# Layer normalization on transposed x, with centring and variances as TensorE products, at the start of a graph layer

**Trace summary.** One profiled execution on the slowest core, in us unless ns is written; L12 is line 12 of the kernel. 1 busy time (PEld: TensorE's weight loads), 2 busy tenths in 40 slices (PEclk: granted clock), 3 DMA queues, 4 the chain that ended last, 5 costly groups with the idle time before them and its releaser, 6 DMA issues.

```text
span 819.1 us, 11697 instructions
## 1 busy us (share of the span) xinstructions
PE 608.0 (74%) x4836; PEld 469.5 (57%) x4836; DVE 527.4 (64%) x552; ACT 135.3 (17%) x181; POOL 68.0 (8%) x62
## 2 busy tenths in 40 slices
PE   0344546456575959697969696979898989999893
PEld 0234435244454748485848485767676666788672
DVE  1783884355555869887988899899999960100213
ACT  3704933333322020101010000000000000000102
POOL 0122010000000000100010101010101010111300
PEclk9999557759595959697969696989897989999997
DMA  9999999999999999999999899999999999999995
GB/s 370 422 421 421 419 390 398 421 419 420 391 419 420 420 416 417 397 403 415 420 394 412 358 403 384 400 420 410 418 421 420 419 419 422 418 420 421 421 419 205
DMA packets 50564, 332.31 MB, mean 406 GB/s; under 512 B 5456, under 2 KB 5712, under 8 KB 14416
## 3 DMA queue, kind: packets, MB, share of 16 engines
q1 hardware_dynamic: 50224, 331.37, 98.4%
q10 hardware_dynamic: 288, 0.20, 0.1%
HBM read 329.45 MB, written 2.10 MB: 405 GB/s over the span
## 4 chain that ended last, share of the span: by engine, by line
issue 36%; PE 25%; DVE 21%; DMA 12%; POOL 4%; ACT 1%; DVEq 0%; ACTq 0%; POOLq 0%; SPq 0%
PE acc L517 22%; DVE racc L669 16%; DMA tiles<-adjt_dram 11%; POOL tiles L466 2%; DMA tiles<-consts_dram 1%; POOL dinv L470 1%; PE dps L535 1%; PE dps L544 1%; POOL y L474 1%; DVE rs L681 1%; DVE tiles L709 1%; DVE tiles L700 1%; DVE tiles L702 0%; PE acc L562 0%; ACT tiles L611 0%
## 5 line engine op out<-in xcount | busy, mean ns | idle before, releaser
L517 PE MATMUL acc<-tiles,y 128*64 128x256 f32 x4096 | 494.6, 403 | 42.3 <-POOL y L474 21.8
L669 DVE TENSOR_TENSOR racc<-racc,tiles 128x1024 f32<-128x1024 f32 x340 | 418.4, 1231 | 61.6 <-DMA tiles<-adjt_dram 41.4
L517 PEld LDWEIGHTS acc<-tiles,y 128*64 128x64 f32 x4096 | 357.1, 146 | 159.5 <-issue 53.3
L626 ACT ACTIVATE tiles<-tiles 128x2048 f32<-128x2048 f32 (+3 forms) x68 | 105.5, 1553 | 249.9 <-DMA tiles<-adj_dram 249.9
L529 PE MATMUL dps<-cst,tiles 128*128 128x1 f32 x256 | 49.8, 324 | 73.8 <-DMA tiles<-adjt_dram 73.8
L529 PEld LDWEIGHTS dps<-cst,tiles 128*128 128x128 f32 x256 | 48.7, 293 | 80.8 <-DMA tiles<-adjt_dram 80.8
L729 DVE TENSOR_TENSOR tiles<-acc,rs 128x256 f32<-128x256 f32 x16 | 6.7, 416 | 109.5 <-PE acc L517 109.5
L470 POOL TENSOR_TENSOR dinv<-deg,power 128x4 f32<-128x4 f32 x16 | 22.8, 1423 | 548.7 <-DVE deg L690 354.6
L535 PE MATMUL dps<-cst,rs 128*128 128x1 f32 x128 | 29.8, 354 | 26.0 <-DVE rs L681 25.9
L664 DVE TENSOR_TENSOR racc<-tiles 128x1024 f32<-128x1024 f32 x16 | 19.6, 1225 | 40.3 <-DMA tiles<-adjt_dram 39.9
L535 PEld LDWEIGHTS dps<-cst,rs 128*128 128x128 f32 x128 | 28.6, 329 | 27.2 <-DVE rs L681 27.2
(11 more groups left out here) (41 smaller groups left out, 150.6 us busy)
## 6 DMA issues: line engine op xcount, KB each, us to landing
tiles<-adjt_dram SPq DMA_DIRECT2D x239, 1024.0 KB, 15.4
tiles<-adj_dram SPq DMA_DIRECT2D x45, 1024.0 KB, 16.8
tiles<-adjt_dram SPq DMA_DIRECT2D x34, 512.0 KB, 15.4
tiles<-adj_dram SPq DMA_DIRECT2D x12, 768.0 KB, 15.1
tiles<-xn_dram SPq DMA_DIRECT2D x1, 2048.0 KB, 8.1
tiles<-xt_dram SPq DMA_DIRECT2D x2, 1024.0 KB, 24.3
out_dram<-tiles SPq DMA_DIRECT2D x4, 256.0 KB, 2.6
out_dram<-tiles SPq DMA_DIRECT2D x2, 512.0 KB, 2.7
```

The source lines that it names most:

```text
L517: mm = nc.tensor.matmul(row[F * h:F * (h + 1), :], y[:, RB * u["c"] + k, :], tile(ld)[:, k, HALF * h:HALF * (h + 1)], start=opens and k == ...
L626: last = nc.scalar.activation(piece(ld)[:, r], piece(ld)[:, r], ACT.Copy, accum_out=farpart[:, g % 2, k + r, at:at + 1])
L669: nc.vector.tensor_tensor(racc[:], racc[:], tile(ld)[:, 2 * a:2 * a + 2], ALU.add).then_inc(summed, 1)
```

**Timings so far.**

| what | value |
|---|---|
| time, median of 3 runs (lowest to highest) | 813.78 us (813.12 to 816.15) |
| the profiled execution: its time, its span | 820.92 us, 819.1 us |
| TensorE / its weight loads | 608.0 us (74%) / 469.5 us (57%) |
| VectorE | 527.4 us (64%) |
| ScalarE / GpSimd | 135.3 us (17%) / 68.0 us (8%) |
| moved by DMA | 332.31 MB, mean 406 GB/s |
| chain of waits | issue 36%, PE 25%, DVE 21%, DMA 12%, POOL 4% |

**Reference program.**

```python
h = jnp.maximum(_layernorm(x, axis=-1), 0.0)          # (x - mean) / sqrt(var + 1e-5), over the 64 features
# _L0_gnn_ref(h, W, b, gamma, beta, adj):
A = adj with 1.0 added on the diagonal
d = jax.lax.rsqrt(A.sum(axis=1))
A_hat = d[:, None] * A * d[None, :]
out = A_hat @ (h @ W + b)
out = (out - out.mean(axis=0)) * jax.lax.rsqrt(out.var(axis=0) + BN_EPS) * gamma + beta
return x + leaky_relu(out, 0.01)
```

**Patch.** x comes transposed from the host (features in partitions, two halves of a chunk stacked). TensorE multiplies it by a centring matrix (I - 1/64 in two blocks); ScalarE squares the centred values out of PSUM and VectorE applies relu out of PSUM; TensorE forms the variances as products of the squares with a column of 1/64, and h W without the factor 1/sqrt(var), which VectorE applies to the product in place of to h, in front of the bias. The transposes and ScalarE's copy of them are gone. TensorE does all eight chunks ahead of its other work; VectorE and ScalarE begin chunk t at step int(1.5 t), and VectorE's second part stands three steps behind. The constants take a slot of their own, so four slots are kept until the normalization is over, and the model's assumed time for that goes from 80 to 55.

```diff
-LN_BANKS = (5, 6)
+LN_BANKS = (4, 5, 6)
-PACE = 3
+LN_STEP, LN_BEHIND = 1.5, 3
-X_SLOTS, SCRATCH_SLOT = (SLOTS - 3, SLOTS - 2), SLOTS - 1
+CONST_SLOT, X_SLOTS, SCRATCH_SLOT = SLOTS - 4, (SLOTS - 3, SLOTS - 2), SLOTS - 1
...
-    for s in (*X_SLOTS, SCRATCH_SLOT):
-        free_at[s] = 80.0
+    for s in (CONST_SLOT, *X_SLOTS, SCRATCH_SLOT):
+        free_at[s] = 55.0
...
-    now = dict(pe=0.0, dve=15.0, act=15.0, load=6.0)
+    now = dict(pe=0.0, dve=10.0, act=10.0, load=6.0)
...
+        def norm_at(n):
+            return next((t for t in range(CH) if int(LN_STEP * t) == n), None)
...
         def _(pool):
+            for t in range(CH):
+                pool.wait_ge(var_ready, t + 1)
+                if t >= 1:
+                    pool.wait_ge(normed, t)
+                nc.gpsimd.tensor_tensor(rstd, var, power[:], ALU.pow).then_inc(rstd_ready, 1)
             for step in steps:
-                t = prologue(step["n"], 1)
-                if t is not None:
-                    pool.wait_ge(var_ready, t + 1)
-                    nc.gpsimd.tensor_tensor(rstd, var, power[:], ALU.pow).then_inc(rstd_ready, 1)
...
-            def h_transposed(t):
-                pe.wait_ge(h_ready, t + 1)
+            def centred(t):
                 if t >= 1:
-                    pe.wait_ge(ht_ready, t)
+                    pe.wait_ge(relu_ready, t)
+                nc.tensor.matmul(xc_t[:], centre, xs[:, t], start=True, stop=True).then_inc(xc_mm, 1)
+
+            def h_product(t):
+                pe.wait_ge(sq_ready, t + 1)
+                if t >= 1:
+                    pe.wait_ge(var_ready, t)
                 for r in range(RB):
-                    mm = nc.tensor.transpose(h_tp[:, P * r:P * (r + 1)],
-                                             xc[:, 2 * r:2 * r + 2, :].rearrange("p b f -> p (b f)"), ident)
-                mm.then_inc(ht_tp, 1)
-
-            def h_product(t):
-                pe.wait_ge(ht_ready, t + 1)
+                    mm = nc.tensor.matmul(var_mm[:, 2 * r:2 * (r + 1)], sq[:, t % 2, P * r:P * (r + 1)], average,
+                                          start=True, stop=True)
+                mm.then_inc(var_in, 1)
+                pe.wait_ge(relu_ready, t + 1)
                 if t >= 1:
-                    pe.wait_ge(x_ready, t)
+                    pe.wait_ge(normed, t)
                 for r in range(RB):
-                    mm = nc.tensor.matmul(h_mm[:, P * r:P * (r + 1)], h_t[:, P * r:P * (r + 1)], w2,
+                    mm = nc.tensor.matmul(h_mm[:, P * r:P * (r + 1)], h_t[:, t % 2, P * r:P * (r + 1)], w2,
                                           start=True, stop=True)
                 mm.then_inc(x_mm, 1)
...
+            centred(0)
+            for t in range(CH):
+                if t + 1 < CH:
+                    centred(t + 1)
+                h_product(t)
...
         def _(act):
-                t = prologue(step["n"], 0)
+                t = norm_at(step["n"])
                 if t is not None:
-                    act.wait_ge(xc_ready, t + 1)
-                    nc.scalar.activation(sq, xc, ACT.Square).then_inc(sq_ready, 1)
-                t = prologue(step["n"], 3)
-                if t is not None:
-                    act.wait_ge(ht_tp, t + 1)
-                    if t >= 1:
-                        act.wait_ge(x_mm, t)
-                    nc.scalar.activation(h_t.rearrange("p (q i) -> p i q", i=RB),
-                                         h_tp[:].rearrange("p (i q) -> p i q", i=RB), ACT.Copy).then_inc(ht_ready, 1)
+                    act.wait_ge(xc_mm, t + 1)
+                    if t >= 2:
+                        act.wait_ge(x_mm, t - 1)
+                    nc.scalar.activation(sq[:, t % 2], xc_t[:], ACT.Square).then_inc(sq_ready, 1)
...
         def _(dve):
-                    link(nc.vector.tensor_reduce(mean.unsqueeze(2), xs, AX.X, ALU.add))
-                    link(nc.vector.tensor_scalar(mean, mean, 1.0 / F, None, ALU.mult))
-                    nc.vector.tensor_tensor(xc.rearrange("p (i h) f -> p h i f", h=2),
...
-                    link(nc.vector.tensor_reduce(var.unsqueeze(2), sq, AX.X, ALU.add))
-                    nc.vector.tensor_scalar(var, var, 1.0 / F, LN_EPS, ALU.mult, ALU.add).then_inc(var_ready, 1)
...
-                    link(nc.vector.tensor_scalar(xc, xc, 0.0, None, ALU.max))
-                    nc.vector.tensor_tensor(xc, xc, rstd.unsqueeze(2).to_broadcast([P, CB, F]),
-                                            ALU.mult).then_inc(h_ready, 1)
...
+                t = norm_at(step["n"])
+                if t is not None:
                     dve.wait_ge(sq_ready, t + 1)
+                    if t >= 2:
+                        dve.wait_ge(x_mm, t - 1)
+                    nc.vector.tensor_scalar(h_t[:, t % 2], xc_t[:], 0.0, None, ALU.max).then_inc(relu_ready, 1)
+                t = norm_at(step["n"] - LN_BEHIND)
+                if t is not None:
+                    dve.wait_ge(var_in, t + 1)
+                    if t >= 1:
+                        dve.wait_ge(rstd_ready, t)
+                    nc.vector.tensor_scalar(var, var_mm[:, 0:CB], LN_EPS, None, ALU.add).then_inc(var_ready, 1)
+                    dve.wait_ge(x_mm, t + 1)
+                    dve.wait_ge(rstd_ready, t + 1)
+                    nc.vector.tensor_tensor(
+                        y_chunk(t).rearrange("p (s r) f -> p r s f", s=2),
+                        h_mm[:].rearrange("p (r s f) -> p r s f", s=2, f=F),
+                        rstd.rearrange("p (r s) -> p r s", s=2).unsqueeze(3).to_broadcast([P, RB, 2, F]),
+                        ALU.mult).then_inc(normed, 1)
+                    dve.wait_ge(normed, t + 1)
+                    nc.vector.tensor_tensor(y_chunk(t), y_chunk(t), bias.unsqueeze(1).to_broadcast([P, CB, F]),
                                             ALU.add).then_inc(x_ready, 1)
```

More of the change, by code:

```diff
@@ L305, in make_chains, with layer_kernel @@
     return chains, finals, program
-def layer_kernel(nc, xn_dram, xt, adj, adjt, consts, out):
+def layer_kernel(nc, xs_dram, xt, adj, adjt, consts, out):
     fp32 = mybir.dt.float32
@@ L348, in layer_kernel @@
         dcol = [rs[:, HALF * j:HALF * (j + 1)] for j in range(2)]
[L349 to L355, removed]
+        xs = pool_t[:, X_SLOTS[0]:X_SLOTS[1] + 1].rearrange("p s r k -> p (s r) k")
+        scratch, late_consts = pool_t[:, SCRATCH_SLOT], pool_t[:, CONST_SLOT, 0, 0:2 * P + F + 2]
+        sq, h_t = scratch[:, 0:2], scratch[:, 2:4]
+        w2, bias = late_consts[:, 0:P], late_consts[:, P:P + F]
+        centre, average = late_consts[:, P + F:2 * P + F], late_consts[:, 2 * P + F:2 * P + F + 2]
+        var, rstd = (pool_t[:, CONST_SLOT, 1, CB * j:CB * (j + 1)] for j in range(2))
         acc = [ctx.enter_context(nc.psum_tensor(f"acc{j}", [P, TS], fp32)) for j in range(BANKS)]
         dps = ctx.enter_context(nc.psum_tensor("dps", [P, TS], fp32))
-        h_tp, h_mm = (acc[b] for b in LN_BANKS)
+        xc_t, h_mm, var_mm = (acc[b] for b in LN_BANKS)
         swp = dps[:, HALF:HALF + 6]
@@ L392, in layer_kernel @@
         power_set = sem("power_set")
-        xc_ready, sq_ready, var_ready, rstd_ready = sem("xc_ready"), sem("sq_ready"), sem("var_ready"), sem("rstd_ready")
-        h_ready, ht_tp, ht_ready, x_mm, x_ready = sem("h_ready"), sem("ht_tp"), sem("ht_ready"), sem("x_mm"), sem("x_ready")
+        xc_mm, sq_ready, relu_ready, var_in, x_mm = sem("xc_mm"), sem("sq_ready"), sem("relu_ready"), sem("var_in"), sem("x_mm")
+        var_ready, rstd_ready, normed, x_ready = sem("var_ready"), sem("rstd_ready"), sem("normed"), sem("x_ready")
         swapped, other_stat = sem("swapped"), sem("other_stat")
@@ L426, in wait_slot, with y_chunk @@
                 eng.wait_ge(used, before["product"]["m"] + 1)
-        def prologue(n, stage):
-            n -= stage
-            return n // PACE if 0 <= n < PACE * CH and n % PACE == 0 else None
+        def norm_at(n):
+            return next((t for t in range(CH) if int(LN_STEP * t) == n), None)
+        def y_chunk(t):
+            return y[:, CB * t:CB * (t + 1), :]
         block = ctx.enter_context(nc.Block())
@@ L435, in _ @@
         def _(sp):
-            sp.dma_start(xn, xn_dram).then_inc(x_in, 16)
+            sp.dma_start(xs, xs_dram.rearrange("p (t i) -> p t i", t=CH)).then_inc(x_in, 16)
             for ld in loads:
@@ L440, in _ @@
                     wait_slot(sp, before)
-                elif ld["slot"] in X_SLOTS or ld["slot"] == SCRATCH_SLOT:
+                elif ld["slot"] in (CONST_SLOT, *X_SLOTS, SCRATCH_SLOT):
                     sp.wait_ge(x_ready, CH)
@@ L575, in _ @@
             pe.wait_ge(const_in, 32)
-            made = spreads = swaps = 0
-            for kind, u in pe_program:
[L578 to L585, removed]
+            pe.wait_ge(x_in, 16)
+            centred(0)
[3 more added lines that the diff above has]
+                h_product(t)
+            spreads = swaps = 0
+            for kind, u in pe_program:
```

(51 more changed lines are left out.)

**After the run.** New time over old: 1.0153, so slower.

The changed kernel takes 827.56 us (median of 4 runs, 825.98 to 828.57) against 813.54 us of the kernel before (4 runs, 813.12 to 816.15): a ratio of 1.0153, with a 95% interval of 1.0132 to 1.0174. It is slower by some 14 us. (The spans of the profiled executions differ less, 825.1 against 819.1 us, as that of before took 820.92 us, 7 us over its median.)

A forecast was written before the change was run, and what follows sets the result against it. The prediction took the kernel to wait for its loads at the start, the adjacency streaming at about 420 GB/s. Winning back dips of 2.5 and perhaps 0.7 us gave 813.8 - 3.2 = 810.6 us, expected between 806.5 and 814.5 us.

The forecast's parts named there:

- the parts follow closely in the steps, so the normalization is over near 48 us: At the start: with its parts pulled up to the first 14 steps, the normalization should be over near 48 us.
- 103 us had been forecast: Row 1's products, after the earlier normalization, should start near 103 us, 13 us sooner.
- none of the early microseconds lies on the path: At the start: time saved there is not itself on the path, since the load stream goes on through most of it.
- VectorE is relieved of three passes: In each of eight chunks, three full passes leave VectorE, 16.4 us; relu reading PSUM may give back some 2 us.
- a dip of 2.5 us in 120 to 140 us: Load stream at 367 GB/s instead of 420 in 120 to 140 us, from row 1's late degree; 2.5 us comes back.
- the 3.2 us that were summed up: Whole forecast gain: 2.5 us from 120 to 140 us and perhaps 0.7 us near 210 us, expected to last.
- The 0.7 us of it near 210 us: A smaller dip of the load stream near 210 us, of which perhaps 0.7 us comes back.
- The strongest way to the other side: New slot plan doubles the 460 to 480 us loss of 3.9 us, early gain lost: 817.7 us; chance of slower 0.10.

**Why the prediction was wrong.**

The main cause: row 0's degree (its complete row sum), and with it row 0's first product, came late, the product at 91.3 us in place of 70.6 us. The load that needs the slot which it frees could be issued only at 95.7 us, and the stream of loads stood nearly still from 85 to 97 us. By the stream's rate that cost 13.5 us; the measured time rose by 14.0 us (827.56 against 813.54 us).

**That the parts follow closely in the steps, so the normalization is over near 48 us: this step failed.** I took the time from the place of the parts in the order of steps and from the time at which the loads of those steps land. The parts were held by one another. Each chunk goes through TensorE, ScalarE, VectorE and GpSimd, and because VectorE had the relu of chunk t+2 ahead of the variance of chunk t, the chunks formed a loop of 7.84 us a turn, in which every engine waits for the one before it. The last bias was added at 81.5 us. With VectorE's second part put two steps behind in place of three, and nothing else altered, a turn took 3.9 us, row 0's first product began at 74.1 us, the stream did not stop, and the kernel took 813.29 us, 0.9978 of before (0.9959 to 0.9997). Even there the last bias came at 61.4 us, not near 48 us. Row 1's products began at 111.4 us in the changed kernel, where 103 us had been forecast.

**That none of the early microseconds lies on the path, as the stream goes on through them: this failed too, as it holds only up to a point.** The loads already in the queue kept the stream going to about 85 us. In the kernel before, the load that takes the slot of row 0's first product was issued at 75.3 us; with two steps behind, in the new plan, at 78.6 us (product begun at 74.1 us), and the stream did not stop. With that order kept and VectorE delayed by 20.3 us of repeated sums in front of row 0's degree, the product began at 94.8 us, the load went out at 99.5 us, and the time rose from 813.29 to 832.97 us. Once the stream had stopped, delay counted in full and more: between the kernel with the centring early on TensorE (product at 88.4 us, 822.82 us) and this one, 6.4 us of delay cost 10.2 us. The forecast priced row 1's degree and put row 0's at nothing, without asking when it would come.

**That VectorE is relieved of three passes: true of its busy time, not of when it is done.** It was busy 15 us less over the kernel, but it sat waiting in front of the relus and of the scalings: 11.5 us for squares and 5.5 us for 1/sqrt between 31.5 and 52 us. Row 0's first tile was added at 51.9 us; in the kernel before, at 31.5 us. No sum of row 0 ran ahead of a chunk's part that stood before it in VectorE's program. The Trainium skill, "TensorE: Matmul & The Clock Gate", section "Architectural detail: the array is 16× 32×32, not 1× 128×128", calls the queues of ScalarE and VectorE strict FIFO. By that rule no sum of row 0 can go ahead of a chunk's part that still waits, and the trace agrees: none did, with the first at 51.9 us.

**That a dip of 2.5 us in 120 to 140 us, from row 1's late degree, can be won back: the dip went, but the gain was hidden here.** In that stretch the stream went from 367 to 421 GB/s. With two steps behind, the dip was gone as well and row 1's first product stood at 96.4 us in place of 116.3 us. That kernel was faster than before by 1.1 us in the medians (813.29 against 814.39 us; the interval of the ratio allows 0.2 to 3.3 us), so whether all of the 3.2 us that were summed up came back is not shown. The 0.7 us of it near 210 us did not: from 200 to 220 us the stream moved 412 GB/s before, a loss of 0.4 us, and 412 GB/s with two steps behind.

**The strongest way to the other side, a new plan that loses more near 470 us: it was not that.** The new plan and the four slots held are also in the kernel of 813.29 us. In the changed kernel the stretch from 460 to 480 us moved 376 GB/s, more than the 338 GB/s of before. The new plan has a smaller part: it wants row 0's first product one load earlier, some 2.5 us of the reserve; what that alone would cost was not measured.

What stays open is TensorE's clock. In the loop its W and centring products took 2.0 and 1.9 us at a granted clock of 0.50; with two steps behind they took 1.1 us each at 1.00, until 36 us. As only the order was altered, the clock followed from it: TensorE was busy 1.14 us of 24 to 28 us in the changed kernel, where the granted clock began to fall (0.87, then 0.50), and 3.33 us there with two steps behind, where it stayed at 1.00. The Trainium skill, page "TensorE: Matmul & The Clock Gate", section "What's actually happening", names two levels, 1.2 and 2.4 GHz; the ratio of the W product's times at the granted 0.50 and 1.00, 2.04 to 1.13 us, agrees roughly.

Order and clock are not told apart in the 3.9 us saved in a turn. At the full clock the three-step loop would lose 1.7 us of its 7.8 us (an estimate from the four durations above). But at the low clock the two-step order could not turn in 3.9 us either, as with the centring early on TensorE the three groups of products of a chunk took 5.5 us one behind the other, the turn 7.1 us and the kernel 822.82 us. One product more a chunk brought the granted clock only to between 0.57 and 0.86 at that place and left the time at 828.81 us. How fast the changed order would be at the full clock was not seen.

**What to carry to other kernels.**

When chunks are pipelined over several in-order engines, write down the loop that the order of parts makes (which part of chunk t stands behind which part of chunk t+2) and add up one turn: a distance of three steps in place of two made 7.8 us of 3.9 us, with TensorE's slower clock that went with it. When work moves to the front of an in-order engine, ask what stands behind it and which buffers it frees; here it was the first row's degree. Here the queue of loads hid a wait that ended at 78.6 us altogether, and the same wait cost 13.5 us when it ended at 95.7 us, so a small delay says nothing on the price of a larger one.

**What the runs showed of the hardware.**

- The column of the granted clock and TensorE's durations need not agree. In the kernel before it showed 1.00 from 40 to 44 us, where the W product took 2.08 us, as long as at 0.50 in the changed kernel; at 75.2 us it took 1.25 us. With the centring early on TensorE the column showed 1.00 from 24 to 48 us, while the W product took 1.9 us. The duration of the same product is the safer sign.
- VectorE's relu of 128x512 took 691 ns out of PSUM, 427 ns out of SBUF: 8 x 0.264 = 2.1 us of the 16.4 us saved by the passes taken away went back there.
